# Attention values stationary in four column groups, softmax sums from ScalarE's accumulator, values projected in five units

### What is the reference?

```python
# B, T, E = 16, 256, 256; 16 heads of 16; 77 context rows per batch; 16 routed and 2 shared experts
q = layernorm(x) @ Wq.T + bq; k = ctx @ Wk.T + bk; v = ctx @ Wv.T + bv
scores = q @ k.T * 16 ** -0.5 + attn_mask          # per head, 256 x 77
probs = softmax(scores); out = probs @ v           # per head
x = x + tanh(g_xattn) * (out @ Wo.T + bo)
h = layernorm(x)
p = softmax(h @ router_w.T); gate = top 4 of the 16 probabilities
x = x + tanh(g_ffn) * (shared experts(h) + sum of the 4 gated experts(h))   # gelu MLPs of width 128
```

### What does the change do?

- Attention output: the value blocks become the stationary operand, 32 columns (two heads) at a time in four column groups of the array, each with two chunks of 128 contraction rows; the transposed probabilities of two tiles (256 tokens) stream past. The result is already transposed, so its transpose goes, and one unit covers two tiles.
- Sums: each exponential also writes its row sum with `accum_out`. VectorE inverts the sums, spreads each over 16 columns, TensorE transposes that, ScalarE copies it back, and VectorE multiplies it into the head outputs. The ones are gone. The transposed probabilities have four buffers instead of two.
- Values: projected for 256 context rows at a time in chunks of 128, in five units, where it was eight units of two batches with 77 rows each.
- Router logits: the router's weights (padded to 32 columns) are stationary in four column groups, one per tile; the result is copied by ScalarE and transposed once.
- Expert output buffers are 4 instead of 5, those of the last pass 6 instead of 4, and its output lies in the same buffer. The due times of all steps are new (not shown), and with them the order on each engine.

```diff
 NCH = C * HCH
-VW = P + HPC
+CG, CH = P // 32, 2
 CTX = B * S
...
 PAD_PARTS = 4
-XG, YR, CR = 10, 5, 4
+XG, YR, CR = 10, 4, 6
 TAKES_Y = {"ACT": 0, "DVE": 1}
 NBANK = 8
 KW = [412, 410, 410]
-V_UNITS = B // BPG
+V_ROWS = 2 * P
+V_UNITS = -(-CTX // V_ROWS)
 VB = 2
...
         k_scr = dram("k_scr", [C, P, CTX])
-        v_scr = dram("v_scr", [V_UNITS, S, 2 * E])
+        v_scr = dram("v_scr", [CTX, E + D])
         xs = [dram(f"xs{s}", [DUMMY[s] + P, ROW]) for s in range(len(SEGS))]
         ys = [dram(f"ys{s}", [(b - a) * TOK * YROWS, E]) for s, (a, b) in enumerate(SEGS)]
         tab_d = [dram(f"tab_d{s}", [2, P], I32) for s in range(len(SEGS))]
         w_ffn = sb("w_ffn", [P, NE, 4 * P])
         w_qo = sb("w_qo", [P, 2, C * E])
-        w_rt = sb("w_rt", [P, C * N_ROUTED])
+        w_rt = sb("w_rt", [P, C * RW])
         k_blk = sb("k_blk", [P, 2, C, KB_W])
-        v_blk = sb("v_blk", [P, 2, C, HCH, VW])
-        soft = sb("soft", [P, 2 * NCH * P + RS * C * HSP])
+        v_blk = sb("v_blk", [P, 2, C, CG, CH, 2 * D])
+        soft = sb("soft", [P, TILES * NCH * P + RS * C * HSP])
         xq_t = sb("xq_t", [P, C, TOK])
         o_t = sb("o_t", [P, C, TOK])
-        o_n = sb("o_n", [P, TILES, E])
         q_t = sb("q_t", [P, 2, C, TOK])
...
         nmx = sb("nmx", [P, RS, H])
-        rden = sb("rden", [P, 2, C, HPC])
+        p_sum = sb("p_sum", [P, TILES, H])
+        r_den = sb("r_den", [P, C * T])
         r_max = sb("r_max", [P, TILES])
...
             def value_blocks(b):
-                r, i, j = b % 2, b // BPG, b % BPG
+                r = b % 2
                 if b < 2:
                     sp.wait_ge(v_zeroed, 1)
                 else:
-                    wait_full(sp, ("PV", ((b - 2) // BPG, 2 * (b % BPG) + 1)))
-                sp.wait_ge(v_stored[i % VB], 16 * (i // VB + 1))
-                v_b = v_scr[i][:, j * E:(j + 1) * E].rearrange("s (c d) -> s c d", c=C)
+                    wait_full(sp, ("PV", ((b - 2) // BPG, b % BPG)))
+                for i in range(b * S // V_ROWS, (b * S + S - 1) // V_ROWS + 1):
+                    sp.wait_ge(v_stored[i % VB], 32 * (i // VB + 1))
+                v_b = v_scr[b * S:(b + 1) * S, 0:E].rearrange("s (c d) -> s c d", c=C)
                 for h8, s0, rows, k, p0 in V_PIECES:
-                    sp.dma_start(v_blk[p0:p0 + rows, r, :, k, D * h8:D * h8 + D],
+                    g, h = h8 // 2, h8 % 2
+                    sp.dma_start(v_blk[p0:p0 + rows, r, :, g, k - g, D * h:D * h + D],
                                  v_b[s0:s0 + rows, :, D * h8:D * h8 + D]).then_inc(vblk_loaded[r], 16)
...
                 act.wait_ge(max_done, 2 * (TILES * n + t) + c + 1)
+                if n:
+                    act.wait_ge(rden_done, BPG * (n - 1) + t // 2 + 1)
                 r = (TILES * n + t) % RS
                 for h in range(HPC):
                     s = scr[:, r, c, S * h:S * h + S]
-                    last = nc.scalar.activation(s, s, ACT.Exp, bias=nmx[:, r, HPC * c + h:HPC * c + h + 1])
+                    hh = HPC * c + h
+                    last = nc.scalar.activation(s, s, ACT.Exp, bias=nmx[:, r, hh:hh + 1],
+                                                accum_out=p_sum[:, t, hh:hh + 1])
                 last.then_inc(exp_done, 1)
             def take_pt(n, t, i):
                 u = ("PT", (n, t, i))
                 k = min(4, NCH - 4 * i)
                 wait_full(act, u)
-                nc.scalar.activation(p_t[:, t % 2, 4 * i:4 * i + k, :].rearrange("p k n -> p (k n)"),
+                nc.scalar.activation(p_t[:, t, 4 * i:4 * i + k, :].rearrange("p k n -> p (k n)"),
                                      bank(u)[:, 0:k * P], ACT.Copy).then_inc(bank_free[BANK[u]], 1)
-            def take_ot(n, j):
-                u = ("OT", (n, j))
+            def take_sums(n, j):
+                u = ("RD", (n, j))
                 wait_full(act, u)
-                nc.scalar.activation(o_t[:, :, T * j:T * j + T], bank(u)[:, :].rearrange("p (c n) -> p c n", c=C),
-                                     ACT.Copy).then_inc(bank_free[BANK[u]], 1)
+                nc.scalar.activation(r_den[:, :], bank(u)[:, :], ACT.Copy).then_inc(bank_free[BANK[u]], 1)
             def take_x2(n, j):
                 u = ("X2", (n, j))
                 wait_full(act, u)
                 nc.scalar.activation(x2_t[:, :, T * j:T * j + T], bank(u)[:, :].rearrange("p (c n) -> p c n", c=C),
                                      ACT.Copy).then_inc(bank_free[BANK[u]], 1)
+            def take_logits(n):
+                u = ("R", (n,))
+                if n == 0:
+                    for i in range(V_UNITS):
+                        wait_free(act, ("V", (i,)))
+                wait_full(act, u)
+                nc.scalar.activation(lg_t[:, :], bank(u)[:, 0:P], ACT.Copy).then_inc(bank_free[BANK[u]], 1)
             def router_exp(n):
...
                 if i >= VB:
-                    dve.wait_ge(v_stored[i % VB], 16 * (i // VB))
+                    dve.wait_ge(v_stored[i % VB], 32 * (i // VB))
                 wait_full(dve, u)
-                nc.vector.tensor_tensor(v_st[0:S, i % VB, :].rearrange("p (j n) -> p j n", j=2),
-                                        bank(u)[0:S, :].rearrange("p (j n) -> p j n", j=2),
-                                        bc_mid(bv_b[0:S, :], 2), ALU.add).then_inc(bank_free[BANK[u]], 1)
+                chunks = value_chunks(i)
+                if chunks[-1][1] == P:
+                    last = nc.vector.tensor_tensor(v_st[:, i % VB, :].rearrange("p (j n) -> p j n", j=2),
+                                                   bank(u)[:, :].rearrange("p (j n) -> p j n", j=2), bc_mid(bv_b[:, :], 2),
+                                                   ALU.add)
+                else:
+                    for r0, n, j in chunks:
+                        last = nc.vector.tensor_tensor(v_st[0:n, i % VB, j * E:(j + 1) * E],
+                                                       bank(u)[0:n, j * E:(j + 1) * E], bv_b[0:n, :], ALU.add)
+                last.then_inc(bank_free[BANK[u]], 1)
             def additive_mask(n):
...
                                         negate=True).then_inc(max_done, 1)
-            def take_heads(n, t):
-                u = ("PV", (n, t))
-                both = bank(u)[:, 0:C * VW].rearrange("p (c w) -> p c w", c=C)
+            def invert_sums(n, j):
+                dve.wait_ge(exp_done, 2 * (TILES * n + 2 * j + 2))
+                sums = p_sum[:, 2 * j:2 * j + 2, :].rearrange("p t h -> p (t h)")
+                nc.vector.reciprocal(sums, sums).then_inc(inverted, 1)
+                dve.wait_ge(inverted, BPG * n + j + 1)
+                nc.vector.tensor_copy(r_den[:, :].rearrange("p (k d) -> p k d", d=D), bc_last(sums, D)).then_inc(rden_done, 1)
+            def take_heads(n, j):
+                u = ("PV", (n, j))
+                if n:
+                    wait_full(dve, ("O", (n - 1, j)))
                 wait_full(dve, u)
-                nc.vector.reciprocal(rden[:, t % 2, :, :], both[:, :, P:VW]).then_inc(rden_done, 1)
-                dve.wait_ge(rden_done, TILES * n + t + 1)
-                nc.vector.tensor_tensor(o_n[:, t, :].rearrange("p (c h d) -> p c h d", c=C, h=HPC),
-                                        both[:, :, 0:P].rearrange("p c (h d) -> p c h d", h=HPC),
-                                        rden[:, t % 2, :, :].unsqueeze(3).to_broadcast([P, C, HPC, D]),
-                                        ALU.mult).then_inc(bank_free[BANK[u]], 1)
+                wait_free(dve, ("RD", (n, j)))
+                nc.vector.tensor_tensor(o_t[:, :, T * j:T * j + T], bank(u)[:, :].rearrange("p (c n) -> p c n", c=C),
+                                        r_den[:, :].rearrange("p (c n) -> p c n", c=C), ALU.mult)\
+                    .then_inc(bank_free[BANK[u]], 1)
             def residual(n, j):
...
             def shift_logits(n):
-                u = ("R", (n,))
-                lg = bank(u)[:, 0:TILES * N_ROUTED].rearrange("p (t n) -> p t n", t=TILES)
+                u = ("RT", (n,))
+                lg = bank(u)[:, 0:P].rearrange("p (t n) -> p t n", t=TILES)[:, :, 0:N_ROUTED]
                 wait_full(dve, u)
...
                 dve.wait_ge(c_part, 2 * i + 2)
-                nc.vector.tensor_tensor(o_c[:, r, :], y_c[:, r, 0, :], y_c[:, r, TOP_K, :], ALU.add).then_inc(c_sum, 1)
+                nc.vector.tensor_tensor(y_c[:, r, 1, :], y_c[:, r, 0, :], y_c[:, r, TOP_K, :], ALU.add).then_inc(c_sum, 1)
             nc.vector.memset(k_blk[:, :, :, :], 0.0).then_inc(k_zeroed, 1)
...
                 refill(u)
-                for j in range(2):
-                    b = 2 * i + j
-                    mm = whole(bank(u)[0:S, j * E:(j + 1) * E],
-                               [(ctx_t[:, c, b * S:(b + 1) * S], w_half(w_kv, 1, c, 0, E)) for c in range(C)])
+                for r0, n, j in value_chunks(i):
+                    mm = whole(bank(u)[0:n, j * E:(j + 1) * E],
```

(131 more changed lines are left out.)

122 lines of the change are left out of this document (39 added, 83 removed), and 222 rows, old and new, of the table DUE.

### What does the profiler show before the change?

The page is one execution under the profiler, slowest core; times in us unless marked ns, Lnnn a source line. Parts: engine busy times, 40 slices in busy tenths (PEclk is TensorE's granted clock), DMA queues, the critical chain, the costliest instruction groups (busy, mean ns, idle before and its releaser), DMA issues.

```text
span 584.8 us, 12112 instructions
## 1 busy us (share of the span) xinstructions
PE 540.2 (92%) x3636; PEld 443.5 (76%) x3636; DVE 403.5 (69%) x1290; ACT 370.2 (63%) x971; POOL 279.2 (48%) x287
## 2 busy tenths in 40 slices
PE   4899799999999995997999999999899899999997
PEld 2467778777886874887889788888799798886665
DVE  2485785998796996674488554667644569676997
ACT  1374797668875683964488999877586346442111
POOL 2000100755717337037675577767777766765000
PEclk9999899999999998899999999999999999999999
DMA  6226933547525519488765654677965998983773
GB/s 223 84 31 162 330 80 81 156 119 234 143 68 192 150 47 153 108 275 256 223 191 151 195 161 151 190 231 155 246 173 159 315 324 270 301 305 106 303 240 115
DMA packets 97975, 108.16 MB, mean 185 GB/s; under 512 B 42724, under 2 KB 85228, under 8 KB 97240
## 3 DMA queue, kind: packets, MB, share of 16 engines
q1 hardware_dynamic: 85624, 77.88, 46.7%
q0 software_dynamic: 12288, 29.51, 14.7%
HBM read 56.29 MB, written 48.55 MB: 179 GB/s over the span
## 4 chain that ended last, share of the span: by engine, by line
PE 60%; SPq 10%; ACT 9%; DMA 8%; DVE 5%; issue 4%; POOL 3%; another core or an unknown queue 2%; DVEq 0%; POOLq 0%; ACTq 0%
PE bank L1275 37%; PE bank L1497 7%; SPq L592 5%; PE bank L1449 4%; ACT soft L774 4%; PE bank L1351 4%; PE bank L1471 3%; DMA x_in<-in_x 3%; POOL ys L1248 3%; SPq L581 2%; PE bank L1339 2%; DMA ys<-x_res 2%; DMA soft<-ys 1%; DVE st L896 1%
## 5 line engine op out<-in xcount | busy, mean ns | idle before, releaser
L1248 POOL DMA_INDIRECT ys<-y_sb,early x144 | 145.1, 1007 | 65.7 <-issue 38.7
L1238 POOL DMA_INDIRECT xs<-xrow,slot x112 | 111.3, 993 | 98.3 <-DVE slot L1065 66.4
L774 ACT ACTIVATE soft<-soft,nmx 128x77 f32<-128x77 f32 x512 | 132.7, 353 | 17.6 <-DVE nmx L945 17.4
L1275 PE MATMUL bank<-v_blk,soft 128*128 128x136 f32 x640 | 82.4, 286 | 4.5 <-DMA v_blk<-v_scr 3.2
L1275 PEld LDWEIGHTS bank<-v_blk,soft 128*128 128x128 f32 x640 | 79.0, 195 | 8.3 <-issue 4.4
L1275 PE MATMUL bank<-x_t,w_up 128*128 128x128 f32 x576 | 75.0, 277 | 2.6 <-DVE w_up L1155 2.6
L1275 PEld LDWEIGHTS bank<-x_t,w_up 128*128 128x128 f32 x576 | 71.8, 192 | 5.6 <-issue 3.9
L1497 PE MATMUL bank<-w_ffn,hid 128*128 x288 | 74.1, 387 | 1.0 <-issue 0.6
L1230 POOL TENSOR_TENSOR rstd<-ve,neg_half 128x2 f32<-128x2 f32 (+1 forms) x24 | 20.2, 844 | 93.4 <-DVE ve L903 93.2
L936 DVE SCALAR_TENSOR_TENSOR soft<-bank,am_b 128x308 f32<-128x308 f32 x128 | 54.6, 469 | 8.7 <-PE bank L1339 4.3
L1155 DVE COPY w_up<-w_ffn 128x256 f32 x144 | 39.3, 316 | 30.7 <-PE bank L1275 21.6
(11 more groups left out here) (113 smaller groups left out, 807.4 us busy)
## 6 DMA issues: line engine op xcount, KB each, us to landing
early<-xs SPq DMA_DIRECT2D x144, 129.0 KB, 2.6
soft<-ys SPq DMA_DIRECT2D x28, 640.0 KB, 6.5
xrow<-xrow SPq DMA_DIRECT2D x28, 384.0 KB, 4.0
xs<-in_pad SPq DMA_DIRECT2D x34, 129.0 KB
x_in<-in_x SPq DMA_DIRECT2D x8, 512.0 KB, 4.3
w_ffn<-in_wffn SPq DMA_DIRECT2D x1, 4096.0 KB, 13.7
ys<-x_res SPq DMA_DIRECT2D x7, 512.0 KB, 4.5
out_rows<-xn SPq DMA_DIRECT2D x28, 128.0 KB
```

What stands on the lines that cost most here:

```text
L774: last = nc.scalar.activation(s, s, ACT.Exp, bias=nmx[:, r, HPC * c + h:HPC * c + h + 1])
L1238: nc.gpsimd.indirect_dma_start(xs[s][:, :], bass.IndirectOffsetOnAxis(ap=slot[:, n % 2, t, k:k + 1], axis=0), xrow[:, n % 2, t, k, :], Non ...
L1248: nc.gpsimd.indirect_dma_start(ys[s][:, :], bass.IndirectOffsetOnAxis(ap=xg[:, q % XG, b, E:E + 1].bitcast(U32), axis=0), y_sb[:, q % YR, ...
L1275: mm = nc.tensor.matmul(dst, lhs, rhs, start=k == 0, stop=k == len(pairs) - 1)
```

### How fast was the old version?

| | |
|---|---|
| median time | 595.84 us |
| time of the profiled execution | 586.62 us |
| its span | 584.8 us |
| TensorE busy (matmuls) | 540.2 us (92%) |
| VectorE busy | 403.5 us (69%) |
| ScalarE busy | 370.2 us (63%) |
| GpSimd busy | 279.2 us (48%) |
| chain that ended last, by engine | PE 60%, SP's queue 10%, ACT 9%, DMA 8%, DVE 5%, issue 4%, POOL 3% |

### What did the forecast say?

TensorE bounds the first half before the change, ScalarE after it; GpSimd's scatters leave little to win in the second. Four groups at about 2 us, nothing much behind: 9 us off 595.8, so 587 us, range 567 to 606.

### Faster or slower?

Change in run time: -3.4%.

The changed kernel takes 571.55 us (median of four runs, 571.09 to 578.96) where the kernel before took 593.89 us beside it: a ratio of 0.966, 95% interval 0.959 to 0.973. That is about 20 us by the ratio (22 by the two medians). The profiled execution of the changed kernel took 578.96 us (span 577.1) and is the slowest of its four, that of before took 586.62 and is the fastest of its own; the two traces show less of the gain than the medians do.

The account below looks back on a forecast made before the run.

Parts of the forecast that it names:

- Column groups overlap as row groups do: Attention's probability-times-value matmuls on TensorE: four column groups at about 2.9 at once, 41 us in place of 82.4.
- Router and values: TensorE's router logits fall from 15.0 to about 8 us with their transpose, the value projection from 15.3 to about 9.5.
- A softmax sum costs 0.09 us of ScalarE: Each of ScalarE's 512 exponentials also delivers a sum at 0.09 us: 46 us in all, near 6 per token group.
- TensorE falls to 95 us in the stretch from 60 to 180 us: First half, three token groups in 120 us: TensorE's busy time drops from 115.1 to 95 us.
- The bound goes over to ScalarE, so only 2 us per group come off: First half: ScalarE rises to 111 of 120 us and sets the pace; only 2 or 3 us per group come off.
- The gain spread over the first four groups: First four token groups: about 2 us off each, nothing much behind them, 9 us in all.
- GpSimd's scatters leave little to win in the second half: Second half: 144 scatters at 1.0 us, 0.27 us issue between, and 112 earlier ones leave a faster TensorE little to win.
- The other side: Slower, chance 0.25: sums cost 0.19 us each, ScalarE needs 130 us for 120, or column groups run serially; near 612 us.

### Why was the prediction right in time and only half right in its reasons?

**The outcome and its cause.** The kernel went from 593.9 to 571.6 us (ratio 0.966, 0.959 to 0.973), inside the forecast range of 567 to 606 and faster as forecast, but with about 20 us where 9 were summed. The range was wide enough (39 us) to hold it; that is no merit of the sum, whose terms don't quite meet either: 111 us of ScalarE for 115.1 of TensorE over three groups is 1.4 us a group, not 2 or 3. The main cause is TensorE's lighter work in the head outputs, 37.3 us for 82.4, through four column groups at once. Computing them twice gave TensorE 25 us back and took the whole gain away (586.24 us beside 586.21 of before, ratio 0.999). It pays only together with an order of the steps that fits it.

**Column groups overlap as row groups do: right.** The rate was carried over from the scores, 51 ns a row where serial rows of that width would cost 146 (an estimate from 129 ns for 136 columns), and gave 41 us. Measured are 37.3. That the groups do it is shown by extra rows put into one group alone: 512 rows took 115.0 us, 225 ns each, beside 73 ns for as many rows over four groups, and that kernel took 665 us. Two stretches of TensorE's time line show it at a glance, of the kernel before and of the changed one (start us, us, operation, count):

```profile
150.97 2.48 PE L1275 MATMUL bank<-v_blk,soft 128*128 128x136 f32 x20
153.28 1.89 PE L1275 MATMUL bank<-w_qo,o_t 128*128 128x256 f32 x8
...
157.12 2.55 PE L1275 MATMUL bank<-v_blk,soft 128*128 128x136 f32 x20
...
```

```profile
152.61 1.93 PE L1407 MATMUL bank<-soft,v_blk 128*32 128x256 f32 x32
...
159.90 1.96 PE L1316 MATMUL bank<-w_qo,o_t 128*128 128x256 f32 x8
...
172.54 0.81 PE L1379 MATMUL bank<-k_blk,q_t 32*128 32x154 f32 x16
...
```

Before, 20 rows are one tile: 2.48 us, so two tiles take about 5. After, 32 rows are two tiles, and take 1.93.

**Router and values: right.** Forecast were about 8 us for the router logits with their transpose and 9.5 for the value projection, measured 6.0 + 2.2 and 9.7.

**A softmax sum costs 0.09 us of ScalarE: right, by luck.** No row of before priced it; it was taken as a little under half of the shortest instruction shown. The exponentials with their reads went from 132.7 to 175.9 us for 512, 0.084 each.

**TensorE falls to 95 us in the stretch from 60 to 180 us: too low.** It fell to 101.8. The lower granted clock is likely most of the difference (it was not varied alone): 0.985 over the kernel before, 0.946 in the changed one, and 0.99 and 0.91 in that stretch. The granted clock between the first and the fifth router went from 0.98 to 0.87. The low stretches are at half speed (1.2 for 2.4 GHz). One that the trace shows came where TensorE had waited for others: after a wait of 4.4 us for the residual, which ended at 226.5 us, 16 rows of scores took 1.41 us, where they take 0.81 elsewhere. Of the 57.5 us that head outputs, values and router logits lost (82.4 + 15.3 + 15.0 less 37.3 + 9.7 + 8.2), TensorE's total shows 35 (540.2 to 504.9); most of the rest (22) came back as longer rows of work that was not changed, such as the probability transposes, now 50.9 us for 46.0, and the 512-column shared and dense expert rows, 62.7 for 59.2.

**The bound goes over to ScalarE, so only 2 us per group come off: this step failed.** It read a busy share of nine tenths as a bound. ScalarE was as full as forecast, 112.8 of 120 us (111 forecast). But with the sums left out, 46 us less ScalarE work, the kernel gained only 5 to 8 us (563.9 us, ratio 0.957), and from the first router to the fifth it was no faster (156.8 us, beside 155.5 in a kernel with the sums and the column groups issued one after another). ScalarE was busy 24 us less in that stretch. Doubling the head outputs in the first five groups, 16.1 us more TensorE work, cost 8 to 13 us, and the same stretch grew to 170.1 us, 14.6 us more for 17.3 us more of TensorE. Between 60 and 180 us TensorE was 85% busy and ScalarE 94%, and yet a microsecond of TensorE was worth three to six times as much over the whole kernel. The chain through that stretch, shares by line, for the kernel before (88 to 203 us) and the changed one (77 to 193):

```profile
by line: PE bank L1275 49.7%; SPq L592 8.7%; DMA x_in<-in_x 7.3%; PE bank L1351 5.1%; PE bank L1339 4.7%; SPq L581 4.2%; DVE st L896 3.6%; issue 2.8%; ACT soft L774 1.8%; PE bank L1397 1.7%; PE bank L1313 1.5%; DVE xn L915 1.2%; PE bank L13
...
```

```profile
by line: PE bank L1316 25.7%; ACT soft L789 16.4%; PE bank L1391 8.6%; PE bank L1407 8.2%; DVE soft L968 5.6%; issue 5.1%; DVE nmx L977 3.9%; PE bank L1418 3.2%; PE bank L1437 2.3%; PE bank L1450 2.2%; ACT L826 2.2%; PE bank L1379 1.8%; ACT
...
```

ScalarE's exponentials went from 1.8 to 16.4% of the chain: a part of it, and by the run without sums not the bound. TensorE's steps still come most often, in turn with the others.

**The gain spread over the first four groups: mostly the wrong place.** From the first router to the fourth nothing came off (114.8 us in both kernels), though TensorE had 13 us less to do there (97.0 for 110.0). To the fifth it was 0.9 us (159.5 for 160.4) in the changed kernel's trace, the slowest of its four executions, and 4.9 (155.5) in that of the same work with the column groups issued one after another. That lighter TensorE work, heavier ScalarE and lower clock cancelled there is argued, not shown. The larger part, 10.5 us of lead, was there at the first router, 77.4 for 87.9 us. With the value projection put back to eight units, the first router came at 81.8 us, so 4.4 of them are the values'; where the other 6 come from is not shown.

**GpSimd's scatters leave little to win in the second half: the effect may hold, the reason does not.** Forecast was that GpSimd's scatters of the experts' rows would leave a faster TensorE little to win behind the fourth group. They are as before, 145 us with 0.27 us of issue between them. In the two profiled executions the time from the fifth router to the end is 336.5 us before and 340.2 after, though the eighth router comes 33.9 us earlier. Yet TensorE is full near the end (60.0 of 60 us from 480 to 540 in the changed kernel, with the dense experts of the last group to do), and doubling the head outputs in the last three groups alone, 6 to 10 us of TensorE, cost roughly 3 to 9 us (574.6 us, ratio 0.981, 0.972 to 0.990, an interval that touches the changed kernel's). How much of the gain of 20 us fell behind the fifth router is known only roughly. The changed kernel's trace, its slowest, has a lead of 11.4 us at that router. The trace with the column groups issued one after another (568.6 us) has 15.2 us there and 18.6 at the end, so in it little more came behind, as forecast.

**The new order.** The prediction took the order as given. It is no cause by itself: the old work in the new order took 620.4 us, the new work in the old order 615.1, both slower than the 586 to 590 of before beside them. Both orders were adapted by hand, so a part of these losses can be the adaptation. The likely reason that the relief needs a new order is that the probabilities' transposes have to be asked for when the longer exponentials are done: in the old order they wait 34.9 us for them, in the new 11.2. What a fresh order for the old work could win was not tried.

**The other side.** Column groups one after the other were named as the way to 612 us. It would have been worse: the extra rows in one group, 115 us of TensorE, cost the kernel 94 to 100 us (665.1 us, ratio 1.134). At that price the 78 us between 115.0 and 37.3 come to 63 us or more, so to about 635 us; that is an estimate.

### What carries over to other kernels?

The price of an engine's time is measured by adding to it or taking from it, not read from its busy share: here 46 us of a 94% busy engine were worth 5 to 8 us, and 25 us of one that was less busy, 85%, were worth 15 to 20. Narrow outputs from TensorE (32 columns at a time) belong in four column groups, with the long operand streaming: 3.1 times the rate, and the result comes out transposed. With a fixed order per engine, a change of durations needs a new order before it is judged; the same change in the old order, adapted by hand, lost 4.5%.

### What did the runs show of the hardware?

- Four column groups with 128 contraction rows overlap in fp32: 73 ns for a 256-column row, 225 in one group alone; four rows start within 20 ns and the next four 216 to 240 ns later. An undisturbed unit of 32 such rows takes 1.93 us, 60 ns a row.
- Issued column group by column group, the rows overlapped just as well (36.5 us for 37.3). The Trainium skill, TensorEngine Tiling (Array Packing), Key Properties, says that different tiles can load and multiply in parallel. The trace agrees as far as it goes (it doesn't name the column group): four 32-column weight loads also start within 20 ns.
- `accum_out` on an exponential adds an instruction of 191 ns that overlaps its neighbours; the pair costs 0.084 us more than the exponential alone.
- TensorE relieved got a lower clock: 0.946 for 0.985 over the kernel, 0.87 for 0.98 between the first and the fifth router, where it was busy 132.8 of 159.5 us instead of 147.9 of 160.4. With the head outputs computed twice it was 0.966.
